# A graph layer over a dense adjacency in split precision: first unit in fp32, a matrix of ones made at the start, and earlier places for a chain of DMA additions

**Profiler page.** The page is one execution under the profiler, slowest core; times in us unless marked ns, Lnnn a source line. Parts: engine busy times, 40 slices in busy tenths (PEclk is TensorE's granted clock), DMA queues, the critical chain, the costliest instruction groups (busy, mean ns, idle before and its releaser), DMA issues.

```text
span 429.8 us, 5641 instructions
## 1 busy us (share of the span) xinstructions
PE 417.0 (97%) x2034; PEld 353.1 (82%) x2034; DVE 372.9 (87%) x466; ACT 208.8 (49%) x267; POOL 135.0 (31%) x107
## 2 busy tenths in 40 slices
PE   9999999999999599998999999999999999999995
PEld 8888888888887488887988888888888888888884
DVE  6899989999970799799989989999979797979954
ACT  5786576655330733346147337436342643426411
POOL 2777677389402505012403403203010302003021
PEclk9999999999999699999999999999999999999999
DMA  8989999885696695535535645445645365453101
GB/s 299 379 283 327 292 321 294 235 238 197 204 257 132 162 277 192 185 111 212 180 106 202 216 135 196 162 159 187 205 147 195 129 226 185 146 197 146 49 2 49
DMA packets 25339, 83.99 MB, mean 195 GB/s; under 512 B 2784, under 2 KB 4320, under 8 KB 25312
## 3 DMA queue, kind: packets, MB, share of 16 engines
q1 hardware_dynamic: 22864, 75.77, 50.9%
q0 software_dynamic: 2016, 7.34, 9.0%
q10 hardware_dynamic: 432, 0.52, 0.4%
HBM read 79.43 MB, written 4.19 MB: 195 GB/s over the span
## 4 chain that ended last, share of the span: by engine, by line
PE 87%; issue 6%; DVE 5%; ACT 2%; DVEq 0%; ACTq 0%
PE banks L659 66%; PE banks L718 10%; DVE total L469 2%; PE banks L767 2%; PE banks L677 1%; PE banks L675 1%; PE banks L676 1%; PE banks L709 1%; PE banks L636 1%; ACT h_row L306 1%; ACT adj_hi L303 1%; DVE own L538 1%; PE banks L760 0%; PE banks L691 0%; PE banks L692 0%
## 5 line engine op out<-in xcount | busy, mean ns | idle before, releaser
L303 ACT ACTIVATE adj_hi<-adj_raw 128x1024 fp32r<-128x1024 f32 x127 | 133.8, 1058 | 140.3 <-PE banks L659 137.7
L457 DVE TENSOR_TENSOR adj_lo<-adj_raw,adj_hi 128x1024 fp32r<-128x1024 f32 x127 | 170.5, 1344 | 17.0 <-ACT adj_hi L303 17.0
L659 PE MATMUL banks<-adj_lo,h_hi 128*128 128x512 f32 x472 | 127.2, 391 | 4.7 <-DVE adj_lo L457 4.7
L469 DVE TENSOR_TENSOR total<-total,adj_raw 128x1024 f32<-128x1024 f32 x106 | 128.6, 1214 | 0.0
L659 PE MATMUL banks<-adj_hi,h_hi 128*128 128x512 f32 x472 | 128.5, 394 | 0.0
L659 PE MATMUL banks<-adj_hi,h_lo 128*128 128x512 f32 x472 | 126.2, 389 | 0.0
L659 PEld LDWEIGHTS banks<-adj_lo,h_hi 128*128 128x128 f32 x472 | 89.0, 189 | 23.5 <-DVE adj_lo L457 5.1
L659 PEld LDWEIGHTS banks<-adj_hi,h_lo 128*128 128x128 f32 x472 | 88.6, 188 | 18.7
L659 PEld LDWEIGHTS banks<-adj_hi,h_hi 128*128 128x128 f32 x472 | 87.1, 189 | 16.5
L258 POOL TENSOR_TENSOR own<-own,b_sum 128x1024 f32<-128x1024 f32 x8 | 28.1, 3518 | 102.3 <-ACT own L352 102.3
L264 POOL TENSOR_TENSOR x_sb<-x_sb,own 128x1024 f32<-128x1024 f32 x7 | 23.0, 3290 | 116.1 <-ACT own L367 116.1
(11 more groups left out here) (87 smaller groups left out, 378.2 us busy)
## 6 DMA issues: line engine op xcount, KB each, us to landing
adj_raw<-adj_in SPq DMA_DIRECT2D x128, 512.0 KB, 3.3
total_dma<-adj_in POOLq DMA_DIRECT2D x14, 512.0 KB, 7.6
x_sb<-x_in SPq DMA_DIRECT2D x14, 256.0 KB, 7.1
rows_out<-x_sb SPq DMA_DIRECT2D x7, 512.0 KB, 2.6
rows_out<-x_sb SPq DMA_DIRECT2D x3, 128.0 KB, 1.8
x_sb<-x_in ACTq DMA_DIRECT2D x1, 256.0 KB, 6.4
own<-w_neigh SPq DMA_DIRECT2D x1, 256.0 KB, 5.7
...
```

Of the source, the lines that this page charges most:

```text
L303: nc.scalar.activation(adj_hi[:, s % RING, :, :], adj_raw[:, s % RAW, :, :], ACT.Copy).then_inc(s_hi, 1)
L457: nc.vector.tensor_tensor(adj_lo[:, r, :, :], adj_raw[:, s % RAW, :, :], adj_hi[:, r, :, :].bitcast(F32), ALU.subtract).then_inc(s_lo, 1)
L469: nc.vector.tensor_tensor(total[:, q % 2, :, :], total[:, q % 2, :, :], adj_raw[:, s % RAW, :, :], ALU.add).then_inc(s_add, 1)
L659: done = nc.tensor.matmul(banks[:, MAIN[q % 2][k], :], m[:, j, k * P:(k + 1) * P], part[:, r, a, :], start=(j == 0 and stage == 0), stop=F ...
```

**Timings so far.**

| | us |
|---|---|
| median of 3 runs | 433.58 |
| lowest, highest | 433.25, 434.57 |
| the profiled execution, as timed | 431.64 |
| its span in the profile | 429.8 |
| TensorE busy | 417.0 (97%) |
| DVE busy | 372.9 (87%) |
| ACT busy | 208.8 (49%) |
| POOL busy | 135.0 (31%) |

**Computes.**

```
h = jnp.maximum(_layernorm(x, axis=-1), 0.0)
deg = jnp.sum(adj, axis=1, keepdims=True) + 1e-05
h_neigh = (adj / deg) @ h
out = h_neigh @ W_neigh.T + b_neigh + h @ W_self.T + b_self
result = x + relu(out)
```

**Change tried.** Six things are done, all in the code of one core.

1. `first_unit` multiplies `h_row` with `adj_raw`, both in fp32 as loaded, in four matmuls instead of twelve. Unit 0 is not split any more; the first pair of h is split like the others, for the units behind. Unit 0's transfer is cut into two halves with a semaphore each. `adj_hi` and `adj_lo` count from unit 1.
2. The 34 products of zeros with 128 columns become 9 with 512 columns.
3. `make_fold` moves from s = 30 to the start of POOL's queue, ahead of the powers of the first tiles.
4. `dma_from` of the second chain (block 1) goes from 28, 30, 33, 35, 38, 40, 43 to 23, 26, 28, 30, 32, 34, 36.
5. For block 1 the halves, flip and runs move from 50 to 53 to 43 to 46, and the flip and runs of block 2 from 55 and 56 to 49 and 50.
6. Turning, own product and weighing of blocks 1 to 4 move ahead, with four units between turning and own product for blocks 1 to 3.

```
-WARM = 34
+WARM = 9
-    dma_from = [5, 8, 11, 15, 18, 22, 25, 28, 30, 33, 35, 38, 40, 43]
+    dma_from = [5, 8, 11, 15, 18, 22, 25, 23, 26, 28, 30, 32, 34, 36]
-    turn_at = [32, 44, 58, 68, 78] + [16 * q + 8 for q in range(5, Q)]
-    own_at = [36, 48, 61, 71, 81] + [16 * q + 11 for q in range(5, Q)]
-    weigh_at = [38, 53, 63, 73, 83] + [16 * (q + 1) + 2 for q in range(5, Q)]
+    turn_at = [32, 43, 53, 62] + [16 * q + 8 for q in range(4, Q)]
+    own_at = [36, 47, 57, 66] + [16 * q + 11 for q in range(4, Q)]
+    weigh_at = [38, 49, 59, 68] + [16 * (q + 1) + 2 for q in range(4, Q)]
     degrees_at = [w + 1 for w in weigh_at[:-1]]
-    product_at = [31, 42, 57] + [last_unit[q] + 3 for q in range(3, Q)]
+    product_at = [31, 42, 52] + [last_unit[q] + 3 for q in range(3, Q)]
-    halves_at = [(32, 35), (50, 51)]
-    flip_at = [37, 52, 55] + [last_unit[q] + 2 for q in range(3, Q - 1)]
-    runs_at = [38, 53, 56] + [last_unit[q] + 3 for q in range(3, Q - 1)]
+    halves_at = [(32, 35), (43, 44)]
+    flip_at = [37, 45] + [last_unit[q] + 2 for q in range(2, Q - 1)]
+    runs_at = [38, 46] + [last_unit[q] + 3 for q in range(2, Q - 1)]
...
             def load_unit(s):
...
                     old = s - RAW
-                    sp.wait_ge(s_hi, old + 1)
-                    sp.wait_ge(s_lo, old + 1)
+                    if old == 0:
+                        sp.wait_ge(s_used, 1)
+                    else:
+                        sp.wait_ge(s_hi, old)
+                        sp.wait_ge(s_lo, old)
...
+            sp.dma_start(adj_raw[:, 0, 0, :], adj[0, 0, :, 0, :]).then_inc(s_raw0, 16)
+            sp.dma_start(adj_raw[:, 0, 1, :], adj[0, 0, :, 1, :]).then_inc(s_raw[0], 16)
-            for s in range(S):
+            for s in range(1, S):
...
@block.gpsimd
+            make_fold()
             pool.wait_ge(s_consts, 3)
...
-                if s == 30:
-                    make_fold()
...
@block.scalar
+            def make_first_h():
+                for a in range(2):
+                    act.wait_ge(s_first, a + 1)
+                    normalise(a, h_row[:, 0, a, :]).then_inc(s_h0, 1)
...
-            first_split(0)
-            first_half_unit(0)
-            first_half_unit(1)
-            first_split(1)
+            make_first_h()
+            split_h(0)
...
@block.vector
-            nc.vector.memset(p_hi[:, 0, 0:P].bitcast(F32), 0.0).then_inc(s_warm, 1)
+            nc.vector.memset(p_hi[:, 0, :].bitcast(F32), 0.0).then_inc(s_warm, 1)
...
             first_variances(slice(0, 1), 1)
-            first_offsets(slice(0, 1), 1)
-            first_scaled(0)
             dve.wait_ge(s_x1, 16)
             statistics((1,), 2)
             first_variances(slice(1, 2), 2)
-            first_low(0)
-            first_half_unit(0)
+            first_offsets(slice(0, 1), 1)
             first_offsets(slice(1, 2), 2)
-            first_scaled(1)
-            first_low(1)
-            first_half_unit(1)
             pair_statistics(1)
             first_variances(slice(2, 4), 3)
+            split_h(0)
+            first_offsets(slice(2, 4), 3)
             split_unit(1)
-            first_offsets(slice(2, 4), 3)
             pair_statistics(2)
+            split_unit(2)
             split_h(1)
-            split_unit(2)
...
@block.tensor
             def first_unit():
                 for a in range(UJ):
...
+                    pe.wait_ge(*((s_raw0, 16) if a == 0 else (s_raw[0], 16)))
+                    pe.wait_ge(s_h0, a + 1)
+                    for k in range(KC):
+                        done = nc.tensor.matmul(banks[:, MAIN[0][k], :], h_row[:, 0, a, k * P:(k + 1) * P],
+                                                adj_raw[:, 0, a, :], start=(a == 0), stop=False)
                 done.then_inc(s_used, 1)
...
-                nc.tensor.matmul(banks[:, SMALL[0], 0:P], p_hi[:, 0, 0:P], p_hi[:, 0, 0:P], start=True, stop=True)
+                nc.tensor.matmul(banks[:, SMALL[0], :], p_hi[:, 0, 0:P], p_hi[:, 0, :], start=True, stop=True)
```

60 lines of the change are left out of this document (14 added, 46 removed).

**After the run.** Change in run time: -1.4%.

The changed kernel takes **429.09 us**, the median of 17 runs (422.53 to 433.25); the kernel before takes 433.29, the median of 17 runs beside them (430.85 to 435.24). The ratio is 0.986, with a 95% interval from 0.983 to 0.990; like every ratio in this document it compares only runs within 1.5% of the shortest of their kernel (here 8 of the 17), which makes the gain 5.9 us, where the medians of all runs, which are the times given in us, differ by 4.2 us, or 1.0%. So the kernel is faster by more than 0.3% by either measure. Forecast were 427.7 us, from 423.5 to 431.5.

The account below looks back on a forecast made before the run. TensorE, busy 417.0 of 429.8 us, bounds the kernel; time is won only where it idles or runs at the lower clock. 2.5 + 5.0 + 1.2 - 2.85 = 5.85 us off 433.58 gives 427.7, range 423.5 to 431.5.

Parts of the forecast that it names:

- The third sign: At the start on POOL: the prediction is wrong if the first power ends after 7 us.
- The start, 2.5 us: Units 0 to 2: pair 1's low part, ready at 14.65, lets unit 2 end at 16.5, not 18.96; gain 2.5 us.
- rival D: Start: zero products do nothing for the clock, units 0 and 1 run at the lower level; 430.0 us, chance 0.08.
- rival C: POOL's start: the matrix of ones stays slow there, 3.1 us a step; 446 us, chance 0.05.
- The second chain, 8.4 to 3.4 us: Turning of block 1: TensorE's stall shrinks because the seven DMA additions start and land earlier; 5.0 us gained.
- the landing at 133: Second chain's last transfer, issued at 126.1, lands at 133, between 129 and 137, and releases DVE's first half.
- Rival B: Second chain lands at 135 or later, the clock falls, the stall stays 8.4 us; 432.7 us, chance 0.15.
- The 8.4 of before: Kernel before, 139.1 to 154.7 us: 7.2 us of work took 15.6, so the stall is worth 8.4 us.
- A: Chain lands by 130.5 without cost, 424.3 us, or the lead at unit 50 suffices, 424.9; chance 0.2 for both forms.
- Own products and the stretch behind unit 50: Waits of own products 2 and 3 go, 1.2 us gained; DVE's lost lead at unit 50 costs 2.85 us.
- the end of the list: Behind unit 50: split 56 ready 18.3, wanted 17.6; ht_lo for own product 2 ready 22.8, wanted 21.9.
- the fourth unit: Four units between turning and product take away the waits of own products 2 and 3 for ht_lo, 1.2 us.

Follow-up runs that it names:

- e1: Kernel before with only the new start (fp32 first unit, nine wide zero products, new order of first splits); 432.22 us, ratio 0.997.
- e12: Changed kernel with block 0's bias ahead of the chain's last transfer, block 1's halves three units later, and the old start; 422.23 us, ratio 0.976.
- e10: Changed kernel with bias ahead, halves late, and ACT's x transfers issued before its wait for the zeroed tile; 420.36 us, ratio 0.972.
- e8: Changed kernel with 20 extra matmuls of 512 columns on TensorE before the second turning; 427.55 us, ratio 0.988.
- e7: Changed kernel with the matrix of ones back at place 30 of POOL's queue; 437.03 us, ratio 1.010.
- e3: Changed kernel with block 0's bias added on POOL ahead of the second chain's last transfer; 430.40 us, ratio 0.993.
- e4: Changed kernel with DVE's wait for the second chain, at block 1's halves, three units later, behind unit 46; 423.74 us, ratio 0.977.
- e5: Changed kernel with both block 0's bias ahead of the chain's last transfer and block 1's halves three units later; 421.63 us, ratio 0.974.
- e2: Changed kernel with the old start and everything else new; 430.07 us, ratio 0.985.
- e11: Changed kernel with bias ahead, halves late, and own products 2 and 3 three units behind their turnings, as before; 425.24 us, ratio 0.983.

**Why the prediction was right, and where it was not.**

The time came 1.4 us above the forecast and well inside the range. It did so by steps of which some were off in opposite directions, and that is in part luck. By two of the prediction's own signs of being wrong the profiled execution refutes it: the last transfer landed at 139.5, outside 129 to 137, and TensorE idled 7.4 us in one piece, where over 4 was the sign. The third sign did not come: the first power ended at 4.86.

**The start, 2.5 us: mechanism right, size too large.** In the trace of after unit 3 starts 1.6 us earlier than before, and 0.9 of it is left at unit 43; over all traces of each start it is 1.7 and 1.4; the medians give 1.2 (e1) and 0.6 (e12). The term that was off is the time of pair 1's low part. DVE's `h_lo` began at 14.51, not 14.0, TensorE took it up at 15.25, and unit 2 ended at 17.2 and not at 16.5; that of before ended at 18.81, where 18.96 was read. Unit 0 came late as well, at 7.03 and not at 5.8, for two reasons that the prediction did not see. Its first offset stands on DVE behind the statistics of the second tile of x, which began at 5.35, where the first power on POOL was done at 4.86. And ACT issues the transfer of that tile behind the zeroed tile, which is four times as wide now (e10: 1.3 us, with overlapping intervals). That unit 2 decides and not unit 0 was right for this trace: TensorE waits 0.6 us for that `h_lo` (L628 in the waits). The fp32 matmuls take 0.78 us each from start to start and 0.92 by their recorded length, so 3.1 to 3.7 us where 4 was taken; this cost nothing either way. It refutes rival D for after, but not in general: in e8 and e7 the clock was not up for all of unit 0, with x later by 0.5 and 0.7 us.

**The matrix of ones (rival C): refuted.** The selects take 0.41 us each at the start as said, and the first power begins at 4.29 where 4.3 was forecast. The trace and e7 have both prices of one instruction, 0.41 and 2.9 us. This agrees with what the Trainium skill (SBUF, Who interferes with whom) says of a DVE instruction with two SBUF inputs beside a GpSimd instruction that reads SBUF. No run takes DVE's work alone away from beside the selects, so that it is the cause is argued from the two places and not shown. In e7 DVE's splits and additions kept their 1.22 us beside the slow selects; the whole price falls on POOL.

**The second chain, 8.4 to 3.4 us: the right wait, the wrong moment.** That DVE would stand at the first half and not at the join, that relu and h_row would follow, and that TensorE would wait at the turning was right in each step (e3, e4, e5). The step that failed is the landing at 133. In the trace of after four terms of it are off:
- the first transfer went out at 80.9, because the prediction moved it 2.5 us ahead with the start, while in after POOL's norm in front of it ends later than before, not earlier. In e4 it went out at 77.09, in e3 at 78.61, in e5 at 80.19, so this varies with the execution;
- the link behind it took 10.4, from 80.9 to 91.3, where two chains overlap. Rival B named this overlap; the prediction had 8.8 for the link, from 77.0 to 85.8. The other traces with the new transfers have 9.1 to 10.7, so this one was low everywhere;
- five links took 8.56 each, not 8.05;
- the last transfer landed 5.4 us after its issue and not 7, which took 1.6 us back.

With a late landing the clock falls as well, so the stall is steep: about 0 for a landing at 132, 9.7 us for one at 139.5. TensorE also reached the turning at 136.5 and not at 134.7, since the start had gained less; a landing at 133 would have cost it about 1 us and not 2.7. The forecast of 3.4 is between two ends, at some 425 us; none of the 17 runs of after lies between 422.53 and 426.97, and the medians say 7.5.

The 8.4 of before was too small as well, and that saved the forecast. It was read from the profiled execution (8.2 by the unit starts, as unit 47 begins at 154.50 and not at 154.7), which is 1.65 us shorter than the median of its kernel and was granted 0.992 of the clock, where most runs of before on record have 0.984 to 0.988. Before less e12, which has the old start, the new tables and neither wait, is 10.7 to 11.1 us by the medians, of which 0.3 lie behind unit 47; after's tables with the old start (e2) less e12 are 7.8. So the move of the chain gave about 3 us at the median and not 5.0. That is worked out from medians of few runs and is good to a microsecond. Where two ends are this far apart, the middle between them is a time that few executions have, and A and B deserved more of the chance than 0.35.

**Own products and the stretch behind unit 50: 1.2 gained and 2.85 lost; the waits came, but smaller.** The sum over runs does wait for the degrees as foreseen. DVE in after, against the earlier trace rows:

```profile
172.17 0.69 DVE L485 TENSOR_REDUCE part<-total_dma 128x16 f32<-128x512 f32 x1 [6.46 <-PE banks L710]
```

Of the short waits that were to follow, the list of waits shows only that for the degrees, 0.5 us before turning 2. The starts of the matmuls show two more: the products with `adj_lo` begin 0.2 us late in unit 51 (forecast 0.1) and 0.2 in unit 53 (0.3). The step that failed is the end of the list: the split of 56 did not come late (0.7 forecast), and own product 2 began 0.15 us late (0.9 forecast). POOL's addition of x, which was to slow a split, runs from 186.6 to 194.5 in the trace of after, and the split that it slows (2.23 us, at 193.3) comes too late to hold TensorE up. From unit 51 to unit 58 TensorE takes 24.5 us where 22.9 are its own work, so 1.6 were lost and not 2.85. On the other side the fourth unit was priced at the 1.2 us of waits that the kernel before had. In the new tables DVE comes to turning 2 with no lead, and there the unit saves 3.6 (e11). In sum the kernel needs 0.3 us less behind unit 47 than before, where the forecast had 1.65 more: one term too small and one too large.

**The sum.** Forecast: 2.5 + 5.0 + 1.2 - 2.85 = 5.85. Measured by the medians: about 1.2 for the start (e1), about 3 for the stall and 0.3 for own products and the stretch behind unit 50, together 4.5, where the whole gave 4.2. So start and stall were forecast 3.3 us too large, and the last pair 1.95 too dear. In the one pair of profiled executions it is the other way: 0.9 for the start, 1.2 lost between unit 43 and the end (281.3 against 282.5), in all 0.3 us longer. Which of an execution's landings comes is not explained by any run here: with the same code the chain's first transfer moved between 77.1 and 80.9 and its links between 5.9 and 10.5 us.

**Rivals.** A (by its time, in one run of 17) and B both came, in different executions. C fell. D fell for after and came, at unit 0, in e7 and in part in e8. The range held because it had been drawn to the ends of A and most of B.

The best version measured is e10, 420.36 us, 12.5 below the kernel before: the change, with the halves three units later, block 0's bias ahead of the chain's last transfer, and ACT's x transfers first.
